# Two DMA issues of the attention loop move from ScalarE's queue to SyncE's, and the hand-over to the feed-forward stage is reordered

**Profile.** One profiled execution on the slowest core, in us unless ns is written; L12 is line 12 of the kernel. 1 busy time (PEld: TensorE's weight loads), 2 busy tenths in 40 slices (PEclk: granted clock), 3 DMA queues, 4 the chain that ended last, 5 costly groups with the idle time before them and its releaser, 6 DMA issues.

```text
span 1117.7 us, 20013 instructions
## 1 busy us (share of the span) xinstructions
PE 1079.9 (97%) x5324; PEld 770.7 (69%) x5324; DVE 972.5 (87%) x1806; ACT 903.1 (81%) x1609; POOL 642.7 (58%) x615
## 2 busy tenths in 40 slices
PE   6899999999999999999999999979999999999996
PEld 5666666666666666666666666646888888888875
DVE  6989899999999999999999899887787887888884
ACT  6788788788888887888888878778788888888883
POOL 0487778887888788878887888760211211121110
PEclk9999999999999999999999999989999999999998
DMA  6878988988889889889898998891010010011000
GB/s 204 203 184 202 203 197 205 208 209 197 208 203 211 199 205 209 206 198 208 203 209 201 210 203 194 191 258 47 9 49 29 28 56 28 28 33 51 11 13 26
DMA packets 83941, 165.89 MB, mean 148 GB/s; under 512 B 19648, under 2 KB 47808, under 8 KB 83776
## 3 DMA queue, kind: packets, MB, share of 16 engines
q1 hardware_dynamic: 71520, 154.29, 58.7%
q10 hardware_dynamic: 12384, 11.16, 3.5%
HBM read 22.76 MB, written 8.39 MB: 28 GB/s over the span
## 4 chain that ended last, share of the span: by engine, by line
PE 46%; POOL 12%; issue 12%; ACT 9%; SPq 8%; DVE 6%; DMA 5%; ACTq 1%; POOLq 0%; DVEq 0%
PE ring L1039 12%; PE ring L1040 12%; POOL pT L537 11%; SPq L377 7%; ACT rows L608 5%; DMA slot_p<-rows 4%; ACT pT L617 3%; PE s_ps L994 3%; PE s_ps L992 3%; PE s_ps L993 3%; PE o_ps L966 3%; PE o_ps L969 3%; PE o_ps L971 3%; DVE rows L774 2%; DVE rows L807 2%
## 5 line engine op out<-in xcount | busy, mean ns | idle before, releaser
L537 POOL TENSOR_TENSOR pT<-slot_p,pT 128x512 f16<-128x512 f32 x482 | 546.0, 1167 | 125.8 <-ACT pT L617 125.8
L617 ACT ACTIVATE pT<-slot_p 128x512 f16<-128x512 f32 x512 | 296.5, 617 | 73.9 <-DMA slot_p<-rows 70.1
L807 DVE TENSOR_SCALAR_CACHE_REDUCE rows<-s_ps 128x1024 f32<-128x1024 f32 x256 | 309.4, 1209 | 39.3 <-PE s_ps L994 21.4
L774 DVE STREAM_TRANSPOSE rows<-rows 128x1024 f32<-128x1024 f32 x256 | 316.8, 1239 | 6.2 <-issue 4.1
L608 ACT ACTIVATE rows<-rows,bias 128x1024 f32<-128x1024 f32 x256 | 291.7, 1140 | 7.1 <-DVE bias L815 6.8
L992 PE MATMUL s_ps<-keys,q_buf 128*128 128x512 f32 x512 | 249.1, 486 | 7.0 <-DVE rows L807 4.0
L966 PE MATMUL o_ps<-pT,v_hi 128*128 128x512 f16 x512 | 198.1, 387 | 14.4 <-POOL pT L537 7.7
L994 PE MATMUL s_ps<-keys,q_buf 128*128 128x512 f32 x512 | 202.4, 395 | 0.0
L993 PE MATMUL s_ps<-keys,q_buf 128*128 128x512 f32 x512 | 201.0, 393 | 0.0
L969 PE MATMUL o_ps<-pT,v_lo 128*128 128x256 f16 x1024 | 196.5, 274 | 0.0
L971 PE MATMUL o_ps<-pT,v_hi 128*128 128x512 f16 x512 | 195.1, 381 | 0.0
(11 more groups left out here) (98 smaller groups left out, 1327.9 us busy)
## 6 DMA issues: line engine op xcount, KB each, us to landing
slot_p<-rows SPq DMA_DIRECT2D x1024, 128.0 KB, 3.0
x_in<-in_x SPq DMA_DIRECT2D x16, 256.0 KB, 3.3
out<-y_out SPq DMA_DIRECT2D x16, 256.0 KB, 2.4
x_in<-in_xT ACTq DMA_DIRECT2D x30, 128.0 KB, 3.3
o_scratch<-o_sum ACTq DMA_DIRECT2D x29, 128.0 KB, 2.6
o_in<-o_scratch SPq DMA_DIRECT2D x14, 256.0 KB, 3.0
z<-in_w_all ACTq DMA_DIRECT2D x25, 113.0 KB, 2.7
rows<-in_w_all SPq DMA_DIRECT2D x1, 2816.0 KB, 11.1
```

The lines of the kernel that those rows point to most:

```text
L537: nc.gpsimd.tensor_tensor(halves(s % RING, 1), slots_first(pp, s), halves(s % RING, 0), ALU.subtract).then_inc(split, 1)
L617: nc.scalar.activation(halves(s % RING, 0), slots_first(pp, s), ACT.Copy).then_inc(highed, 1)
L774: nc.vector.transpose(row_piece(tile, k), row_piece(tile, k)).then_inc(turned, 1)
L807: nc.vector.tensor_scalar(row_piece(tile, k), s_ps[:, j % 2, :], 1.0, None, ALU.mult, ALU.max, accum_out=part_max[:, tile, k:k + 1]).then_ ...
```

**Old kernel.**

| what | value |
|---|---|
| time, median of 3 runs | 1117.25 us (1116.48 to 1119.62) |
| time of the profiled execution, and its span | 1119.62 us, 1117.7 us |
| busy: TensorE (PE) | 1079.9 us (97%) |
| busy: VectorE (DVE), ScalarE (ACT), GpSimd (POOL) | 972.5, 903.1, 642.7 us |
| SyncE's queue (q1) | 154.29 MB, 58.7% of the 16 engines' span |
| ScalarE's queue (q10) | 11.16 MB, 3.5% |

**Task.**

```python
q = hidden @ Wq.T + bq
scores = q @ memory_keys.T / sqrt(128)
o = softmax(scores) @ memory_values @ Wo.T + bo
x = layernorm(hidden + o)
h = silu(x @ w1.T * s1) * (x @ w2.T * s2)
h = gelu(h @ h1.T * s_h1)
h = gelu(h @ h2.T * s_h2)
out = layernorm(x + h @ w3.T * s3)
```

**Patch.** In every frame the store of a finished output and the load of a later `xT` are issued by SyncE between the exchanges of pieces 3 and 4, and of 6 and 7; before, ScalarE issued both at step 13. In the hand-over, ScalarE rounds steps 4 and 5 of pair 30 ahead of the last four exponentials, and issues the exchanges of the last two pieces itself; VectorE turns pieces before the residual of block 1, and normalises that block in the midst of pair 31's steps; TensorE starts the first layer of block 0 after step 11 instead of step 8, and turns block 1 after pair 31's values; the copy and the split of block 1 come later.

```diff
-FIRST_LAYER_STEP = 8
+FIRST_LAYER_STEP = 11
...
-            sp.dma_start(x_in[:, :], xT[:, pair * 2 * P:(pair + 1) * 2 * P]).then_inc(x_loaded, 16)
+            sp.dma_start(x_in[:, :], xT[:, bass.ds(pair * 2 * P, 2 * P)]).then_inc(x_loaded, 16)
...
                 if valid(p, PAIRS):
                     exchange(p, par if j > PIECES else 1 - par, tile, k)
+                if j == 3 and valid(f - 3, PAIRS):
+                    stage.store_output(sp, f - 3)
+                if j == 6 and valid(f + 2, PAIRS):
+                    sp.wait_ge(q_projected, f + 2)
+                    load_x(f + 2)
...
-        for k in range(PIECES):
-            exchange(PAIRS - 1, 1, 1, k)
+        exchange(PAIRS - 1, 1, 1, 0)
+        exchange(PAIRS - 1, 1, 1, 1)
...
-                if t == 13 and valid(f - 3, PAIRS):
-                    stage.store_output(act, f - 3)
-                if t == 13 and valid(f + 2, PAIRS):
-                    act.wait_ge(q_projected, f + 2)
-                    act.dma_start(x_in[:, :], xT[:, bass.ds((f + 2) * 2 * P, 2 * P)]).then_inc(x_loaded, 16)
...
-        for s in range(STEPS - T_LAG, 4):
+        for s in range(STEPS - T_LAG, 6):
             high_part(PAIRS - 2, 0, s)
+            if s == 3:
+                stage.output_half(act, PAIRS - 3, 1)
         for k in range(PIECES):
             exp_piece(PAIRS - 1, 1, k)
-        stage.output_half(act, PAIRS - 3, 1)
-        for s in range(4, STEPS):
+        for s in range(6, STEPS):
             high_part(PAIRS - 2, 0, s)
-            if s == 6:
+            if s == 7:
                 act.wait_ge(sent[0][0], 16 * GROUPS * PAIRS)
                 stage.keep_x1T(act, 0)
+            for k in (2, 3):
+                if s == (11, 14)[k - 2]:
+                    act.wait_ge(turned, 8 * (PAIRS - 1) + PIECES + k + 1)
+                    send(act, 1, 1, k)
...
-        stage.keep_x1T(act, 1)
         product_high(0, 3)
         stage.output_half(act, PAIRS - 1, 1)
+        stage.keep_x1T(act, 1)
         gelus(0, 1, mid1_done, (mid2_done, 0))
...
         turn_piece(PAIRS - 1, 0, PIECES - 1)
-        stage.residual(dve, 1)
-        for k in range(PIECES):
+        turn_piece(PAIRS - 1, 1, 0)
+        stage.output_sum(dve, PAIRS - 3, 1)
+        for k in range(1, PIECES):
             turn_piece(PAIRS - 1, 1, k)
-        stage.output_sum(dve, PAIRS - 3, 1)
         stage.split_x1(dve, 0)
         for s in range(LATE_STEP, STEPS):
             low_part(PAIRS - 2, 0, s)
-        stage.normalise_x1(dve, 1)
+        stage.residual(dve, 1)
...
         for s in range(STEPS):
             low_part(PAIRS - 1, 1, s)
+            if s == 5:
+                stage.normalise_x1(dve, 1)
...
         product_low(0, 3)
-        dve.wait_ge(in_done, 8)
-        stage.split_x1(dve, 1)
...
         gelu_low(0, 1, 1)
+        stage.split_x1(dve, 1)
         gelu_low(0, 1, 2)
...
             first_layer(0, (2, 3), low_weights)
-            stage.turn_x1(pe, 1)
             for s in range(STEPS):
                 add_values(PAIRS - 1, 1, s)
+            stage.turn_x1(pe, 1)
```

**After the run.** Run time went up by 0.63%.

The changed kernel takes 1124.05 us (median of 4, 1122.45 to 1124.76) against 1117.24 us before (median of 4, 1116.48 to 1119.62): 0.63% slower, ratio 1.0063 with a 95% interval of 1.0050 to 1.0076. The profiled execution took 1123.78 us, its span is 1122.1 us. The one of the kernel before took 1119.62 us, the longest of its four, so the two traces differ by 4.2 us where the medians differ by 6.8 us.

The account below looks back on a forecast made before the run. The prediction took SyncE's exchange queue to be in the loop that sets the attention frame, with under 2 us to spare. From 1117.25 us, plus 7 lost in the frames, minus 3 gained in the hand-over, it gave 1121 us, range 1111 to 1131.

Parts of the forecast that it names:

- SyncE's queue is in the loop that sets the frame: Attention frames: 32 exchanges at 0.64 us take 20.5 us of SyncE's 22.4 us frame, with under 2 us to spare.
- The strongest counter-case: Frame stays TensorE-bound, SyncE's 1.9 us waiting absorbs 1.0 us, hand-over gains 3.07 + 2.38 us: 1112 us; faster by over 0.3%: 0.28.
- The loop's loss: Attention frames: two added SyncE issues delay the last exchange, GpSimd's slack absorbs part; 0.25 us a frame, 7 us over 28.
- what the move gives: Attention frames: ScalarE gains almost nothing from losing the two DMA issues, since they lay behind running activations.
- The issues' own size: SyncE's queue, each frame: store 0.58 us and load about 0.4 us, so the last exchange lands 1.0 us later.
- The hand-over's gain of 3 us: Hand-over: idle time filled on GpSimd and a wait removed from VectorE, less the later first layer's cost; net 3 us gained.
- GpSimd's 3.07 us: Hand-over: steps 4 and 5 going ahead of the exponentials fill most of GpSimd's idle 3.07 us.
- VectorE's 2.38 us: Hand-over: the 2.38 us wait for the deviation of block 1 leaves VectorE's path.
- 1.9 us as lost: Hand-over: the first layer no longer fills TensorE's wait for GpSimd and costs about 1.9 us behind it.

**Why the time was right and its sum only in part.**

The forecast was 1121 us, within 1111 to 1131; the kernel took 1124.05 us. It was the sum of 7 us lost in the loop and 3 us gained in the hand-over.

**The main cause, as the runs show it.** The kernel is slower because SyncE issues the store and the load in the midst of its exchanges, above all the load behind piece 6. With only these two issues moved the kernel took 1125.2 us against 1117.8 us. With the same two on the same queue, but at the point where SyncE waits for GpSimd anyway, it took 1112.3 us. Their place is worth 12.9 us.

**That SyncE's queue is in the loop that sets the frame: right.** The forecast worked out 0.64 us for an exchange and 20.5 us of 22.4 us for the 32 of a frame, with under 2 us of waiting. Each new issue takes 0.7 us, so 20.5 + 1.4 = 21.9 us of work stand in the queue. With both issues in its wait two frames took 44.16 us, 22.1 us each, and TensorE was busy for 249.2 of 250 us. That leaves 0.2 us a frame for waiting. In this kernel 3.4 us of waiting were left in 250 us, 0.3 us a frame; in the changed kernel 12.4 us, 1.1 us a frame, since GpSimd's release itself hangs on exchanges, which are now issued later (this reason is read from the program, no run shows it apart). These sums hold to about half a microsecond only: the three terms of the changed kernel make 23.0 us, and its frames took 22.5 us.

**The strongest counter-case, that the waiting takes up the added time and the frame stays bound by TensorE: wrong as the change is built, right for another place.** It gave 1112 us, which the kernel did take once the issues stood in the wait. That the numbers meet is luck: the counter-case had its 5.4 us from the hand-over and nothing from the frames, and the run had 5.5 us from the frames, without the hand-over's part.

**The loop's loss, 0.25 us a frame and 7 us: its size met by luck.** The loop's part alone cost 1125.19 - 1117.82 = 7.4 us. But it is the difference of two terms, of which the forecast had one. It put what the move gives at almost nothing, since ScalarE's issues lay behind running activations. Of ScalarE that is right. In the kernel before, its rows around both issues (start us, us, what) show no idle time:

```profile
489.75 1.14 ACT L608 ACTIVATE rows<-rows,bias 128x1024 f32<-128x1024 f32 x1
490.52 0.38 ACTq L249 DMA_DIRECT2D o_scratch<-o_sum  x1
490.79 0.19 ACT L608 ACTIVATION_READ_ACCUMULATOR rows<-rows,bias  x1
490.88 0.62 ACT L617 ACTIVATE pT<-slot_p 128x512 f16<-128x512 f32 x1
491.08 0.34 ACTq L650 DMA_DIRECT2D x_in<-in_xT  x1
```

From this exponential to the next 2.17 us pass. In all frames between 220 and 670 us it is 2.17 to 2.19 us, and within 0.01 us of that in the run without these two issues on ScalarE.

The step that failed was to conclude from this that the move gives nothing. Put where the two issues only fill a wait, it is worth 1117.82 - 1112.29 = 5.5 us. The trace shows where this comes out: from 400 to 600 us every frame then takes 22.0 to 22.2 us, where before every second one took 22.46 to 22.65 us. By which path it comes is not shown. The exchanges did land sooner; the view of DMA issues from 400 to 650 us has, before, after, and with both issues in the wait (KB each, median us from issue to landing):

```profile
slot_p<-rows SPq DMA_DIRECT2D x357, 128.0 KB, 3.1
```

```profile
slot_p<-rows SPq DMA_DIRECT2D x355, 128.0 KB, 2.4
```

```profile
slot_p<-rows SPq DMA_DIRECT2D x359, 128.0 KB, 2.8
```

But this median does not follow the time: it was 2.4 us at 1124 us and 2.8 us at 1112 us. The issues' place then takes 12.9 us, not 7. The issues' own size was also short: 1.0 us in the forecast, 1.4 us in the trace, as the time around an issue counts too.

The page DMA: Bandwidth & Descriptors of the Trainium skill says, in its section Rules for kernel authors, that spreading DMAs over several issuing engines does not help bandwidth and only saves issue time. The runs show what issue time can cost: with 8 KB transfers added at the two places the kernel took 10.5 us more. And one queue moved no less than two: from 400 to 650 us it was 206 GB/s in the kernel before and 207 GB/s with the two transfers on SyncE's queue, in its wait.

**Why one issue costs 2 us and another 12.** An issue holds up what stands behind it. Behind piece 6 come pieces 7 and 0 to 4, and by the program each landing frees the score rows that VectorE writes for the next pair, three pieces further on; with the load alone there VectorE waited 14.9 us for exchanges in 250 us, against 7.7 us with it in the wait for GpSimd, and ScalarE 5.3 us instead of 0.9 us for the bias that comes after. That run took 1124.4 us, 11.8 us more than with both in the wait (each time measured against the kernel before beside it). Behind piece 3 an issue holds up only piece 4, the last that ScalarE needs for its next pair. The store alone there cost 2.2 us, the store and the load together 9.8 us. So at this place the loss is not proportional to the time added: the first 0.7 us cost 2.2 us, the next 7.6 us. Wherever the issues stand, the loss comes out at the same wait, that of TensorE and its weight loads for GpSimd. Its total from 400 to 650 us rises with the time of the kernel, but for the order of three runs between 1124 and 1126 us:

| what the kernel has | time, us | TensorE waits for GpSimd, us |
|---|---|---|
| both issues in SyncE's wait | 1112.3 | 3.9 |
| load in the wait, store behind piece 3 | 1115.0 | 9.8 |
| both on ScalarE's queue, as before | 1117.2 | 12.1 |
| the hand-over's part of the change alone | 1118.1 | 13.4 |
| both behind piece 3 | 1122.7 | 14.9 |
| the change | 1124.1 | 20.0 |
| store in the wait, load behind piece 6 | 1124.4 | 21.1 |
| store behind piece 3, load behind piece 6 | 1125.2 | 19.6 |
| as before, two 8 KB transfers added | 1128.3 | 21.5 |

That the two paths to it are VectorE's score rows and ScalarE's next pair is read from the waits; no run took one of them away by itself.

**The hand-over's gain of 3 us: wrong, it is nothing.** The forecast counted two idle times as gained, GpSimd's 3.07 us and VectorE's 2.38 us, and 1.9 us as lost because the first layer no longer fills a wait of TensorE. The hand-over's part alone took 1118.1 us against 1117.8 us. GpSimd's idle time did shrink. In the kernel with only that part, GpSimd (start us, us, what, idle before):

```profile
732.19 8.67 POOL L556 TENSOR_TENSOR pT<-slot_p,pT 128x512 f16<-128x512 f32 x6 [1.88 <-ACT pT L617]
```

waits 1.88 us instead of 3.07 us, and is done at 740.86 us, 18.5 us after the last scores, where before it was 19.7 us. But GpSimd had time. The end of this stretch is set by VectorE, for whose low parts of pair 31 TensorE waits. VectorE's rows before:

```profile
727.47 1.08 DVE L200 SCALAR_TENSOR_TENSOR z<-y_ps,rden,xb 128x128 f32<-128x128 f32 x4
...
750.21 5.49 DVE L779 TENSOR_TENSOR pT<-slot_p,pT 128x512 f16<-128x512 f32 x9
```

and in the kernel with only the hand-over's part:

```profile
728.23 1.25 DVE L779 STREAM_TRANSPOSE rows<-rows 128x1024 f32<-128x1024 f32 x1 [2.68 <-ACT rows L608]
...
741.33 1.11 DVE L200 SCALAR_TENSOR_TENSOR z<-y_ps,rden,xb 128x128 f32<-128x128 f32 x4
742.48 0.87 DVE L180 BATCH_NORM_STATS2 stats<-z 128x6 f32<-128x128 f32 x4
...
747.41 3.69 DVE L784 TENSOR_TENSOR pT<-slot_p,pT 128x512 f16<-128x512 f32 x6
751.02 1.11 DVE L190 TENSOR_SCALAR x<-z,moments,rstd 128x128 f32<-128x128 f32 x4
```

The wait of 2.38 us lay on this path and is gone, but the residual and the statistics of block 1 (741.33 to 743.68 us, 2.35 us) now stand in its place. Before, VectorE did them from 727.47 us on, 3.1 us after the last scores; at that distance it now stands idle for 2.68 us. So the low parts of pair 31 start 25.1 us after the last scores (747.41 - 722.35), only 0.8 us sooner than before (750.21 - 724.34 = 25.9 us), and their run then gives 1.1 us to the normalisation, which before came ahead of it, in a time without low parts to form. Behind the values TensorE turns block 1, 0.4 us that before filled a wait. Gained 0.8, lost 1.1 and 0.4: the second layer starts 0.7 us later after the last scores (38.8 us against 38.1 us). That the first layer no longer fills TensorE's wait, which the forecast booked as 1.9 us lost, costs nothing either: with it after step 8 again the kernel took 1117.7 us against 1118.1 us. The forecast should have gone on to the engine that ends the stretch, and asked what the change puts into the time that it frees there.

**What to carry to other kernels.**

This queue was busy for over 90% of a frame, and the place of two issues on it was worth more than the move itself. For such a queue, name the place where it waits now, put the issue right ahead of that wait, and count from the end of one neighbour to the start of the next, not the issue's own time. Ask of each place which transfers stand behind it and who waits for their landing. When a wait is filled in a hand-over, follow the gain to the engine that finishes the stretch, and see whether moved work was put into its unbroken run.

**What the runs showed that was not expected.**

- How much of the chain of waits a queue fills does not tell its cost: with the load in SyncE's wait and the store behind piece 3, exchanges made up 33.8% of the chain from 400 to 650 us, more than in the changed kernel (26.2%), and the kernel took 1115.0 us.
- An issue shown with 0.36 us takes 0.7 us of SyncE's queue, and one of 8 KB about as much as one of 128 KB (shown with 0.43 to 0.58 us).
- Exchanges of 128 KB landed after a median of 2.4 us instead of 3.1 us in the changed kernel, where ScalarE's queue no longer carries two transfers of 128 KB a frame; with both issues in SyncE's wait it was 2.8 us, and with ScalarE's two transfers kept and two of 8 KB added on SyncE's queue 2.9 us. The median alone does not tell how fast the loop is.
- The eight exchanges that ScalarE issues in the hand-over run beside its activations only in part: in the kernel after, three of them took 3.04 us from 742.25 us on, and ScalarE stood idle for 2.61 us of that ahead of step 15 of pair 30.
